# Routing of two mixtures of experts: the bias loads move from ScalarE's queue to SyncE's, behind the first four weight loads

### What does this kernel compute?

```python
# first mixture (L0_ffn): features = layernorm(x)
rh = relu(features @ router_w1 + router_b1)
top_w, top_i = top_k(softmax(rh @ router_w2 + router_b2), 2)
h1 = relu(features @ expert_w1[e] + expert_b1[e])
h2 = relu(h1 @ expert_w2[e] + expert_b2[e])
y  = h2 @ expert_w3[e] + expert_b3[e]       # for the two experts chosen
x  = x + sum(y * softmax(top_w))
# second mixture (L1_ffn): tokens = layernorm(x)
probs = softmax(tokens @ router_w.T); the two largest, divided by their sum
y = gelu(tokens @ w1[e] + b1[e]) @ w2[e] + b2[e]
x = x + tokens + sum(weight[e] * y)
```

### What does the change do?

The same loads, with the same shapes and semaphores, are issued by SyncE in place of ScalarE, at the point where it has issued `NR` = 4 weight loads. SyncE also takes over the wait for their landing at the end of the stage.

```diff
--- before.py
+++ after.py
@@ -1077,6 +1077,18 @@
 
             return f[:, :, t0 * P:(t0 + n) * P].rearrange("p k (t n) -> p t k n", n=P)
 
+        def load_biases(sp):
+            sp.wait_ge(s["bias_cleared"], 1)
+            with nc.allow_non_contiguous_dma(reason="biases arrive by feature and are laid out by expert"):
+                for l in range(NH):
+                    for base in (0, KB):
+                        for k in range(KD):
+                            sp.dma_start(r.bias_raw[base:base + NE, l, k * P:(k + 1) * P],
+                                         moe.biases[l][:, :, k].rearrange("p e -> e p")).then_inc(s["bias_in"], 16)
+            sp.dma_start(r.out_bias[:, :, :].rearrange("p e d -> p (e d)"),
+                         moe.out_bias.rearrange("(o e) d -> o (e d)", o=1).to_broadcast([P, NE * D])
+                         ).then_inc(s["bias_in"], 16)
+
         def splits(eng_split):
 
             def after_block(b):
@@ -1095,6 +1107,8 @@
                 small(r_out[:, :], moe.router[2])
                 small(r_out_bias[:, :], moe.router[3].to_broadcast([P, NE]))
             for n, (e, l) in enumerate(MATS):
+                if n == NR:
+                    load_biases(sp)
                 if n >= NR:
                     sp.wait_ge(s["weight_used"], n - NR + 1)
                 sp.dma_start(w_raw[:, n % NR, :, :], moe.weights[l][e].rearrange("(k p) n -> p k n", p=P)
@@ -1106,6 +1120,7 @@
                 sp.dma_start(slots[ds(end, GT), :].rearrange("(s p) d -> p s d", p=P), empty[:, :, :]
                              ).then_inc(s["tails_in"], 16)
             sp.wait_ge(s["tails_in"], 16 * NE)
+            sp.wait_ge(s["bias_in"], 16 * (2 * KD * NH + 1))
 
         @block.gpsimd
         def _(pool):
@@ -1168,16 +1183,6 @@
                 act.wait_ge(raw_in[n % NR], 16 * (n // NR + 1))
                 act.activation(r.w_hi[:, e, l, :, :], w_raw[:, n % NR, :, :], ACT.Copy).then_inc(s["weight_hi"], 1)
 
-            act.wait_ge(s["bias_cleared"], 1)
-            with nc.allow_non_contiguous_dma(reason="biases arrive by feature and are laid out by expert"):
-                for l in range(NH):
-                    for base in (0, KB):
-                        for k in range(KD):
-                            act.dma_start(r.bias_raw[base:base + NE, l, k * P:(k + 1) * P],
-                                          moe.biases[l][:, :, k].rearrange("p e -> e p")).then_inc(s["bias_in"], 16)
-            act.dma_start(r.out_bias[:, :, :].rearrange("p e d -> p (e d)"),
-                          moe.out_bias.rearrange("(o e) d -> o (e d)", o=1).to_broadcast([P, NE * D])
-                          ).then_inc(s["bias_in"], 16)
             act.wait_ge(s["small_in"], N_SMALL)
             act.activation(r_hi[:, :, :], r_raw[:, :, :], ACT.Copy).then_inc(s["router_split"], 1)
             split_after = splits(split)
@@ -1192,7 +1197,6 @@
                 if b + 1 < NB:
                     features(b + 1)
                 split_after(b)
-            act.wait_ge(s["bias_in"], 16 * (2 * KD * NH + 1))
 
         @block.vector
         def _(dve):
```

### Where does the old version spend its time?

One profiled execution on the slowest core, in us unless ns is written; L12 is line 12 of the kernel. 1 busy time (PEld: TensorE's weight loads), 2 busy tenths in 40 slices (PEclk: granted clock), 3 DMA queues, 4 the chain that ended last, 5 costly groups with the idle time before them and its releaser, 6 DMA issues. The chain is left out here.

```text
span 4368.0 us, 88599 instructions
## 1 busy us (share of the span) xinstructions
PE 3140.1 (72%) x16197; PEld 2457.4 (56%) x16198; DVE 2722.1 (62%) x7982; ACT 1480.7 (34%) x3632; POOL 2515.8 (58%) x2504
## 2 busy tenths in 40 slices
PE   2766777665999944799167750999999999835782
PEld 1443444343777733799166640777777777634782
DVE  5333333333788867455679982677777777786555
ACT  1333333333555523566132210222222222212561
POOL 3777777775454427233047764777777777526341
PEclk6778776777999966899599985899999999955896
DMA  5333333333000013332420001333333333223346
GB/s 185 105 104 105 104 105 105 105 105 116 8 14 14 13 47 130 94 96 85 137 58 3 3 3 28 96 98 97 98 98 97 98 97 98 75 59 128 110 125 212
DMA packets 260085, 377.75 MB, mean 86 GB/s; under 512 B 94738, under 2 KB 194343, under 8 KB 259756
## 3 DMA queue, kind: packets, MB, share of 16 engines
q0 software_dynamic: 105312, 262.64, 21.0%
q1 hardware_dynamic: 144092, 112.44, 9.0%
q10 hardware_dynamic: 10608, 1.88, 0.3%
HBM read 295.16 MB, written 81.08 MB: 86 GB/s over the span
## 5 line engine op out<-in xcount | busy, mean ns | idle before, releaser
L458 POOL DMA_INDIRECT att_rows<-projected,att_picked x782 | 780.5, 998 | 316.0 <-issue 223.5
L563 PE MATMUL agg_part<-agg_rows,agg_hot 128*128 x1760 | 688.0, 533 | 315.4 <-ACT agg_rows L513 149.7
L458 POOL DMA_INDIRECT agg_rows<-normed,agg_picked x782 | 745.8, 954 | 282.9 <-issue 213.8
L563 PEld LDWEIGHTS agg_part<-agg_rows,agg_hot 128*128 128x128 f32 x1760 | 405.6, 255 | 597.5 <-issue 544.9
L513 ACT ACTIVATE agg_rows<-agg_rows,agg_group_weight 128x256 f32<-128x256 f32 x782 | 354.8, 501 | 668.3 <-DMA agg_rows<-normed,agg_picked 668.3
L535 DVE TENSOR_TENSOR sums<-sums,agg_part 128x257 f32 x440 | 186.7, 424 | 630.8 <-PE agg_part L563 630.3
L2362 PE MATMUL att_part<-att_weighted,att_hot 128*128 128x260 f32 x1760 | 495.6, 405 | 0.2 <-DVE att_weighted L2310 0.2
L1492 POOL DMA_INDIRECT results<-mix_experts_result,mix_experts_result_id x220 | 213.7, 971 | 375.0 <-DVE mix_experts_result L1584 341.2
L2310 DVE TENSOR_TENSOR att_weighted<-att_rows,att_weighted 128x512 f32<-128x512 f32 x440 | 306.7, 697 | 174.2 <-issue 174.2
L2345 PEld LDWEIGHTS att_ps_logit<-att_table,att_hot_turned 128*128 128x128 f32 x1760 | 243.6, 192 | 264.1 <-issue 262.7
L2366 PE MATMUL att_ps_warm<-att_warm,att_ident 128*128 128x512 f32 x880 | 365.9, 497 | 0.0
(11 more groups left out here) (364 smaller groups left out, 6829.9 us busy)
## 6 DMA issues: line engine op xcount, KB each, us to landing
mix_experts_rows<-slots SPq DMA_DIRECT2D x110, 258.0 KB
mix_sum_got<-results SPq DMA_DIRECT2D x28, 896.0 KB
agg_rows<-normed,agg_picked POOLq DMA_INDIRECT x782
att_rows<-projected,att_picked POOLq DMA_INDIRECT x782
projected<-attention_sums SPq DMA_DIRECT2D x7, 910.0 KB
nodes<-x SPq DMA_DIRECT2D x7, 896.0 KB, 12.8
normed<-nodes SPq DMA_DIRECT2D x7, 896.0 KB, 5.5
conv_x_in<-x SPq DMA_DIRECT2D x49, 128.0 KB
```

The lines of the kernel that those rows point to most:

```text
L458: pool.indirect_dma_start(rows[:, half * U + u, g, 0:width], None, source, bass.IndirectOffsetOnAxis(picks.picked[:, at, u * GE + g:u * GE ...
L563: last_mm = pe.matmul(part[u % 2][:, :], hot[:, u % HOT, g, :], rows[:, ds(place, 1), g, :].rearrange("p o d -> p (o d)"), start=(g == 0), ...
```

### How long did it take before?

| | |
|---|---|
| time, median of 3 runs | 4365.73 us (4365.67 to 4366.37) |
| the profiled execution: time, span | 4369.81 us, 4368.0 us |
| mean granted TensorE clock | 0.843 |
| busy share of the span | PE 72%, PEld 56%, DVE 62%, ACT 34%, POOL 58% |
| bias_raw loads on ScalarE's queue | x8 of 3.0 KB, x4 of 4.0 KB |
| out_bias loads on ScalarE's queue | 768.0 KB, 1024.0 KB |
| weight loads on SyncE's queue, 256.0 KB each | x18, median 3.4 us to landing; x16, 3.3 us |
| scatters to slots, L1128, x196 | POOL 194.7 us busy, 166.6 us idle before them |
| queue q10 (that of ScalarE's loads) | 10608 packets, 1.88 MB |

### What was predicted before the run?

Each routing stage's start was taken as bound by ScalarE's queue, where bias issues came first. Savings of 15.4 and 7.2 us, together 22.6, took 4365.73 to 4343.1 us; predicted 4343.5 us, between 4338 and 4351 us.

### What happened to the run time?

About level: a run takes 0.46% less time than it did.

| | before | after |
|---|---|---|
| time, median of 5 runs | 4365.73 us (4363.19 to 4366.64) | 4344.95 us (4342.26 to 4347.54) |
| span, profiled execution | 4368.0 us | 4343.1 us |
| mean granted TensorE clock | 0.843 | 0.846 |

The kernel became 20.8 us faster: ratio 0.9954, 95% interval 0.9942 to 0.9965.

A forecast was written before the change was run, and what follows sets the result against it.

The forecast's parts named there:

- The start of the stages: Start of both routing stages: only r_hi, square root and r_lo remain behind the reciprocal, saving 15.4 and 7.2 us.
- The estimate that the small loads had landed by then: ScalarE's wait at each routing stage's start: small loads, issued at once by SyncE, land by about 1575 and 3858.
- What is moved is hidden: SyncE's queue, first mixture: about 20 us of issues, 1574 to 1595, fit before the fifth weight load, about 1603.5.
- The feared way to a loss: On SyncE, issues take three times as long or packets block weight loads; 30 us lost gives 4373 us; slower 0.01.
- The saving lasts to the end of the stage: From first scatter to the routing stages' end: everything starts earlier, so the 22.6 us together should last.

### Why was the prediction right?

**The cause.** The gain is the time in which ScalarE's in-order queue was held by bias issues ahead of the two operations, router matrix copy and first square root, that the first block needs. Before, VectorE had its reciprocal at 1575.46 and could go on at 1591.41; after, 0.28 us behind the reciprocal. ScalarE's copy of the router's matrix started 0.05 us behind the last issue. With the same loads on the same engine but behind its last block, the kernel took 4347.35 us against 4366.6 us before; with SyncE issuing them ahead of the first weight loads, 4345.89 us; with the second mixture alone put back on ScalarE, 4352.89 us, its routing stage 195.96 us long instead of 187.28 us. Which engine issues and in which order the transfers run made no difference that the times can show; the place ahead of the first block costs.

**The start of the stages: right.** It was forecast that only the copy, the square root and r_lo would remain behind the reciprocal, for savings of 15.4 and 7.2 us. Measured from the stage's start to the COPY with which VectorE begins the first block's normalization: 21.91 to 6.24 us, 15.7 us saved, and 13.24 to 6.04 us, 7.2 us saved. Behind the reciprocal even less remained than was counted, the square root alone: in the first mixture ScalarE's copy had ended at 1571.91, ahead of the reciprocal, and r_lo, the router matrix's low part, ran on VectorE beside the square root, so that VectorE went on 0.28 us behind the reciprocal instead of 0.5. In the second, 1.28 us of the saving is the table load ahead of the square root, which ran from 3865.96 before and now runs at 3838.93, while VectorE still measures the block; the forecast had it as gone without naming it. The estimate that the small loads had landed by then held with room: the copy (r_hi), which waits for them, starts 4.76 and 1.66 us into the stages, the reciprocals end at 5.96 and 5.75 us.

**What is moved is hidden: right.** About 20 us of issues on SyncE were forecast to fit ahead of the fifth weight load. They took 17.8 us and ended at 1588.80; that load went out at 1599.54. With no bias loads at all the first scatter came 32.45 us into the stage, with them 32.47 us. The feared way to a loss, issues three times as long on SyncE or weight loads blocked behind them, did not come.

The Trainium skill, "DMA: Bandwidth & Descriptors", section "Issuing engines are not separate DMA queues", has transfers of SyncE and ScalarE run on the same 16 DMA engines, so that initiating them on several engines saves the sequencer's time alone. The traces agree that this time was what was saved: the 10608 packets of ScalarE's queue became packets of SyncE's, and the start of the stage moved with the held queue. That both queues use the same 16 engines no run here shows by itself. The section calls the time of initiating usually small beside the DMA; here it was 20.5 us in the first mixture and set the start of the stage.

**The saving lasts to the end of the stage: nearly.** It was forecast that everything behind simply moves forward, for 22.6 us in all. The stages are 14.72 and 7.18 us shorter, 21.9 us; the medians say 20.8 us. The second stage did as forecast, within the scatter of its end: it was 187.28 us long here and 188.34 to 188.47 us in the three other kernels whose first block also started 6 us into it. In the first, two terms were missing from the sum. Between COPY and first scatter it took 26.23 us instead of 27.89: 1.66 us more gained, with a granted clock of 0.60 from 1583 to the first scatter, where it had stood at 0.50 through the block. And GpSimd's waits for VectorE at the five later block borders grew from 9.80 us (1.39, 2.00, 2.69, 2.31, 1.41) to 12.04 us (1.61, 2.00, 4.12, 2.00, 2.31), so that the last scatter came only 14.85 us earlier. That the two nearly cancel is luck: the forecast said only that the granted clock could move the time, and put no size on it. The longest of these waits goes with the granted clock of its block, the third row here; trace after, then before (columns: start and end, length, busy PE, PEld, DVE, ACT, POOL, granted clock, DMA share, GB/s):

```profile
...
1599.20:1618.60 19.40, 10.09 (x48) 8.28 (x47) 14.74 (x72) 7.90 (x14) 13.83 (x14) 0.68 0.35 123
1618.60:1638.40 19.80, 11.19 (x48) 9.26 (x47) 15.60 (x73) 7.39 (x13) 13.87 (x14) 0.59 0.39 134
1638.40:1660.30 21.90, 12.98 (x48) 11.05 (x47) 15.07 (x72) 7.90 (x14) 13.77 (x15) 0.50 0.31 109
1660.30:1680.00 19.70, 11.03 (x48) 9.28 (x47) 15.59 (x73) 7.38 (x13) 13.74 (x15) 0.59 0.40 135
1680.00:1700.00 20.00, 11.23 (x48) 9.31 (x47) 15.02 (x72) 7.90 (x14) 13.73 (x15) 0.59 0.34 119
...
```

```profile
...
1658.40:1678.80 20.40, 10.85 (x48) 8.92 (x47) 15.26 (x72) 7.91 (x14) 13.74 (x14) 0.58 0.34 117
...
```

The block that ran at 0.50 of full clock, which is the lower level of 1.2 GHz, for all of its length took 21.90 us; the same block before, at 0.58, took 20.40. It does not follow the bias loads. In a kernel whose first stage has the very same code as the changed one, and only the second mixture put back, the five waits came to 9.92 us and that block took 20.4 us at 0.58; where ScalarE loaded its biases behind its last block, another block ran at 0.50 and the waits were 12.2 us. What decides which block is hit stays open.

### What carries over to other kernels?

A transfer that nobody needs soon still holds the queue of the engine that issues it, and an idle reason of "issue" ahead of a short instruction at the start of a stage is where to look: put such issues on an engine, or at a point of the same engine, where nothing waits behind them. Size the gain by when the next input is ready, not by the length of the issues: 20.5 us of issues gave 15.7 us, since VectorE was busy until 6 us into the stage anyway. And look at the new place as well: an engine idle at the end of a stage may be no free place where the DMA engines are full. With the loads there, the end of the first routing stage took 16.96 us against 12.55 to 13.87 us in the other five traces.

### What did the runs show of the hardware?

Loads in pieces of 4 bytes took long to issue: the eight bias_raw loads of 3.0 KB each took 1.1 to 4.8 us apiece on ScalarE's queue (18.75 us together) and 0.4 to 3.9 us on SyncE's (15.96 us), while a weight load of 256.0 KB was issued in 0.5 us (four in 1.97 us).

```profile
...
L1176 ACTq DMA_DIRECT2D mix_bias_raw<-L_ffn_expert_b x8: 1107/2168/4768, 1570.1 to 1586.7; - x8
...
```

```profile
...
L1086 SPq DMA_DIRECT2D mix_bias_raw<-L_ffn_expert_b x8: 372/1862/3874, 1571.0 to 1584.9; - x8
...
```

(Before, then after; the three figures are the shortest, median and longest of one, in ns.) Their 8 x 768 elements and the broadcast made 6336 packets for 0.81 MB. The Trainium skill, "DMA: Bandwidth & Descriptors", section "Rules for kernel authors", says that a last dimension that is not contiguous becomes one descriptor per element. The packet count agrees: 6144 of the 6336 are as many as these elements.

TensorE's granted clock came back sooner after the shorter pause. Before, TensorE had been idle for 26.5 us, and the clock stood at 0.50 through the first block; after, it had been idle for 10.9 us, and it averaged 0.52 up to 1583 and 0.60 from there to the first scatter, so that part of it ran at the upper level, 2.4 GHz. Two matmuls of the first block's router product took 1.01 us before and 0.62 after, 10 us behind the COPY in both:

```profile
...
1601.49 1.01 PE L1364 MATMUL mix_route_ps_route<-mix_route_f_hi,mix_route_r_hi 128*128 128x384 f32 x2 [0.78 <-ACT mix_route_rh L1156]
...
```

```profile
...
1583.06 0.62 PE L1368 MATMUL mix_route_ps_route<-mix_route_f_hi,mix_route_r_hi 128*128 128x384 f32 x2 [0.78 <-ACT mix_route_rh L1171]
...
```

The four other kernels without issues ahead of the first mixture's first block had that block short as well (26.2 us from COPY to first scatter, against 27.9 before). In the second mixture TensorE had been idle for 59.0 us before and 51.8 us after, the clock stood at 0.50 through the first block in both, and the block took 28.3 us in both. That the pause is the cause was not tested by itself.
